# A Perceiver's two layers on one core: order of the roundings and gathers in the first mixture's block loop

**Profiler page.** The page is one execution under the profiler, slowest core; times in us unless marked ns, Lnnn a source line. Parts: engine busy times, 40 slices in busy tenths (PEclk is TensorE's granted clock), DMA queues, the critical chain, the costliest instruction groups (busy, mean ns, idle before and its releaser), DMA issues. The chain is left out here.

```text
span 1717.8 us, 39132 instructions
## 1 busy us (share of the span) xinstructions
PE 1551.5 (90%) x15530; PEld 1201.3 (70%) x15530; DVE 1208.2 (70%) x2441; ACT 772.0 (45%) x1792; POOL 612.4 (36%) x524
## 2 busy tenths in 40 slices
PE   6988989999988899999999697888889788999998
PEld 3444467545576689999999565566668688698997
DVE  4577879982067368888884535788779777578887
ACT  1232742121134344444443236777738622566664
POOL 2330200000021057666653423678548654112110
PEclk8897999999999999999999998999999989999999
DMA  9993049611032477556554872766300000001001
GB/s 297 314 320 94 1 158 213 133 41 44 0 111 93 141 247 242 197 189 221 199 186 113 248 233 99 233 197 189 118 25 1 16 28 4 13 8 38 25 7 50
DMA packets 151363, 218.43 MB, mean 127 GB/s; under 512 B 38352, under 2 KB 124752, under 8 KB 145296
## 3 DMA queue, kind: packets, MB, share of 16 engines
q1 hardware_dynamic: 115008, 107.80, 22.0%
q0 software_dynamic: 10368, 58.47, 10.4%
q10 hardware_dynamic: 25808, 49.68, 9.1%
HBM read 168.85 MB, written 47.05 MB: 126 GB/s over the span
## 5 line engine op out<-in xcount | busy, mean ns | idle before, releaser
L2045 DVE TENSOR_TENSOR f_hL<-f_hr,f_hH 128x512 fp32r<-128x512 f32 x92 | 137.8, 1550 | 43.5 <-ACT f_hH L1902 43.5
L321 PE MATMUL ps<-kv_ctx,kv_w 128*128 128x257 f32 x512 | 138.2, 407 | 21.9 <-PEq L1743 9.9
L2209 POOL TENSOR_TENSOR a_pr<-a_pr,a_inv 128x1028 f32<-128x1028 f32 x64 | 121.9, 1905 | 71.6 <-DVE a_inv L2321 71.4
L325 PE MATMUL ps<-kv_w,kv_ctx 128*128 128x256 f32 x512 | 127.9, 394 | 13.7 <-ACT kv_kv L345 13.7
L321 PEld LDWEIGHTS ps<-kv_ctx,kv_w 128*128 128x128 f32 x512 | 97.1, 202 | 44.3 <-issue 18.7
L325 PEld LDWEIGHTS ps<-kv_w,kv_ctx 128*128 128x128 f32 x512 | 97.6, 197 | 35.8 <-ACT kv_kv L345 22.0
L111 PE MATMUL ps<-f_xTH,f_w1H 128*128 128x256 f32 x368 | 105.8, 288 | 16.7 <-issue 15.1
L2297 ACT ACTIVATE a_pr<-ps,a_neg 128x257 f32<-128x257 f32 x256 | 117.6, 480 | 0.6 <-DVE a_neg L2340 0.6
L1556 POOL TENSOR_TENSOR b0m_pm<-b_dr,b_gates 128x256 f32<-128x256 f32 x16 | 13.2, 828 | 288.3 <-SPq L1520 259.3
L3190 DVE SCALAR_TENSOR_TENSOR x<-ps,g_gate,x 128x256 f32<-128x256 f32 x256 | 105.2, 475 | 0.0
L111 PE MATMUL ps<-f_w2H,f_hH 128*128 128x256 f32 x368 | 104.1, 283 | 0.0
(11 more groups left out here) (416 smaller groups left out, 4468.7 us busy)
## 6 DMA issues: line engine op xcount, KB each, us to landing
a_kv<-kv SPq DMA_DIRECT2D x64, 513.0 KB, 3.9
kv<-kv_kv ACTq DMA_DIRECT2D x53, 513.0 KB, 5.6
a_ctxT<-in_ctxT SPq DMA_DIRECT2D x32, 514.0 KB, 7.9
a_ctxR<-in_ctx SPq DMA_DIRECT2D x32, 512.0 KB
kv_ctx<-in_ctxT ACTq DMA_DIRECT2D x61, 257.0 KB, 3.6
outs<-f_yo SPq DMA_DIRECT2D x23, 256.0 KB, 2.3
a_vB<-vlast SPq DMA_DIRECT2D x16, 256.0 KB
kv<-f_kv ACTq DMA_DIRECT2D x5, 513.0 KB, 10.7
```

The source lines that it names most:

```text
L321: done = e.matmul(out[:, 0:NK], self.w[:, 0, c, cols(part)], ctx[:, c, :], start=(c == 0), stop=(c == DC - 1))
L325: done = e.matmul(out[:, cols(t, D)], ctx[:, c, cols(t)], self.w[:, 1, c, :], start=(c == 0), stop=(c == DC - 1))
L2045: e.tensor_tensor(h[1][:, j % 2, 2 * q:2 * q + 2, :], hr[:, q, :, :], h[0][:, j % 2, 2 * q:2 * q + 2, :].bitcast(F32), ALU.subtract).then_ ...
L2209: e.tensor_tensor(pr[:, b % RP, :, :], pr[:, b % RP, :, :], inv[:, b % 2, :].unsqueeze(2).to_broadcast([P, HG, NK]), ALU.mult).then_inc(*p ...
```

**Old kernel.**

- median of three runs: 1719.12 us
- the profiled execution, its own time: 1719.8 us
- its span in the profile: 1717.8 us
- granted TensorE clock, mean: 0.959 of full speed
- PE busy: 1551.5 us, 90%
- DVE busy: 1208.2 us, 70%
- ACT busy: 772.0 us, 45%
- POOL busy: 612.4 us, 36%
- the block loop of `experts_0`: about 626 to 927 us from the span's start

**Reference program.**

```
logits = jnp.einsum('btd,ed->bte', x, Wr)
probs = jax.nn.softmax(logits / TEMPERATURE, axis=-1)
topk_vals, topk_idx = jax.lax.top_k(probs, TOPK)
...
h = jax.nn.silu(jnp.einsum('btd,efd->btef', x, W1))
y = jnp.einsum('btef,edf->bted', h, W2)
out = jnp.einsum('bte,bted->btd', gate, y)
```

**Modification.** On POOL the two roundings come ahead of the two weight gathers, and gather1 ahead of gather2. On DVE low1 of the next block comes ahead of the four hL; for block 0, where `turned(1)` stands behind them, low1(1) stays behind the four hL. No instruction is added or removed, and no wait is edited.

```
@@ POOL, @block.gpsimd
                     if j + 2 < BLOCKS:
                         gather_rows(j + 2)
                     if j + 1 < BLOCKS:
-                        gather2(j + 1)
+                        high1(j + 1)
+                    high2(j)
                     if j + 2 < BLOCKS:
                         gather1(j + 2)
                     if j + 1 < BLOCKS:
-                        high1(j + 1)
-                    high2(j)
+                        gather2(j + 1)
@@ DVE, @block.vector
                 for j in range(BLOCKS):
                     if j and j + 1 < BLOCKS:
                         turned(j + 1)
+                        low1(j + 1)
                     for q in range(4):
...
-                    if j + 1 < BLOCKS:
-                        low1(j + 1)
                     if j == 0:
+                        low1(1)
                         turned(1)
                     low2(j)
```

**After the run.** About level: a run takes 0.4% less time than it did.

The changed kernel takes 1716.13 us in the median of 20 runs (1704.02 to 1722.82), the kernel before 1719.95 in 20 (1712.99 to 1726.27). The ratio is 0.996, with an interval of 0.9944 to 0.9976: 4 to 10 us faster, which is small but more than nothing. The two medians are 3.8 us apart, the means 5.8. The forecast was 9.0 us, 1710 in a range of 1700 to 1728. The profiled execution has a span of 1714.7 us.

A forecast was written before the change was run, and what follows sets the result against it. A 12.97 us turn over DVE and POOL bounds the loop, PE needing 12.03. At 12.65 a turn, low2(21) ends at 905.9 and PE leaves at 917.8, not 926.8: 9.0 us gained, 1710 us, range 1700 to 1728.

The forecast's parts named there:

- The bound: Block loop: a 12.97 us turn over DVE and POOL leaves PE, needing 12.03, idle ahead of hidden, 0.94 a block.
- the loss to the pair: PE's 12.03 us block against DVE and POOL's 12.65: 0.62 a block, so outputs waits for low2 from block 7.
- The turn of the pair: DVE and POOL, low2 to low2: serial sum with first row gather held, 12.58, with hand-offs 12.65 us.
- First blocks: Loop start: low2 of block 3 over at 678.2, crowded DMA included; PE has 2.6 us in hand over it.
- The chain by hand: First blocks on DVE and POOL: low2 over at 640.9, 652.3, 663.6, then 676.2 for block 3.
- The allowance for the DMA: First blocks: 2 us (0 to 4.8) for gathers landing later while the DMA engines are full.
- the turn of 11.35 us: First turns of DVE and POOL, from POOL's second row gather, +0.83, through roundings, low1 and four hL to low2.
- the tail: Loop end: from low2(21) at 905.9, low2(22) +6.1 and outputs(22) 5.76, together +11.9, so PE leaves at 917.8.
- The shift passes on whole: Behind the loop all hangs on the last store, so the 9.0 us gain passes on, less some tenths at most.
- A: Rival: gathers aren't held, PE alone sets the pace at 12.03 us a block; gain 18.0, 1701 us; chance 0.17.
- B: Rival: high2 waits for its late gather, 12.95 us a turn as now; gain 3.6, 1715.5 us; chance 0.23.
- C: Rival: gather1 still lands 7.7 us after issue, 14.1 a turn; 17 us later, 1736 us; chance 0.20.

The follow-up runs named there:

- e_split: The changed kernel with low2 in four instructions of 128 x 512; ratio 0.9917 to the kernel before.
- e_g1first: The changed kernel with both weight gathers ahead of the roundings again on POOL, gather1 first; ratio 0.9948 to the kernel before.
- e_split_g1first: The changed kernel with low1 and low2 in four instructions each and both weight gathers ahead of the roundings, gather1 first; 1700.37 us, ratio 0.9893 to before.
- e_pool: The kernel before with only POOL's new order, DVE's as before; five of six times 1737 to 1749 us, one 1711, no ratio given.

**Why the prediction was right, and where it was not.**

**The bound.** PE's idle ahead of hidden, up to 0.8 us in 20 stretches, went as told, and low2 was what came late next; PE's idle is now ahead of outputs. PE's own block was put at 12.03 us; where nothing holds it up it takes 11.95 (11.52 for the matmuls and 0.43 for the transposes, not 0.51), so the idle won back is 1.0 a block and the loss to the pair 0.7.

**The turn of the pair.** Forecast 12.65, measured 12.68 in the turn shown; from low2 of block 3 (over at 679.1) to that of block 21 (906.3) it is 227.2 in 18, 12.62 each. The order within it, held row gather included, is the forecast's. e_split shows the held row gather to be the term that decides between 12.6 and the 12.0 of most of its blocks.

**First blocks: the term that was mis-sized.** On the clock of before (1.8 us later), low2 of block 3 was over at 680.9. The chain by hand gave 676.2, and 2 us for the crowded DMA 678.2. It was 4.7 late, not 2. POOL in the first of these turns, and low1 on DVE:

```profile
637.60 2.50 POOL L1774 DMA_INDIRECT f_xg<-rows,f_token  x1 [0.30 <-issue]
640.40 0.95 POOL L1774 DMA_INDIRECT f_xg<-rows,f_token  x1 [0.30 <-issue]
643.10 1.90 POOL L1762 CAST f_w1H<-f_raw 128x2048 fp32r<-128x2048 f32 x1 [1.75 <-DMA f_raw<-in_L_ffn_W1T,f_wrow]
646.38 2.69 POOL L1768 CAST f_w2H<-f_raw 128x2048 fp32r<-128x2048 f32 x1 [1.39 <-DMA f_raw<-in_L_ffn_W2T,f_wrow]
...
645.03 2.29 DVE L1944 TENSOR_TENSOR f_w1L<-f_raw,f_w1H 128x2048 fp32r<-128x2048 f32 x1 [5.15 <-POOL f_w1H L1762]
```

The allowance for the DMA was about right: high1 stood 1.75 us for W1, which landed 9.8 us from issue, once. The waits of high2 for W2, 1.39 here and 1.29 in the next turn, cost nothing, since low1 ran until 647.3 and 660.1 and would have held high2 anyway. What was too small is the turn of 11.35 us, used twice. It has only the second row gather behind low2, 0.83. In both turns the first row gather was the held one, and the second stood behind it with 0.30 + 0.95: 1.25 us more each time, 2.5 of the 4.7. The remaining 0.4 us lies in hand-offs. So outputs waited from block 3 instead of 7. This accounts for the loop: 9.0 forecast, 6.5 measured in this trace, 2.1 of the 2.5 by low2(21) (908.0 against 905.9), 0.3 by the tail (12.2 us against 11.9).

**Behind the loop: the step that failed in this trace.** "The shift passes on whole" held to the last add of x (8.5 us earlier, PE out of the loop 8.3 earlier) and lost 4 us in the next stretch. The forecast gave the key and value work some tenths; the trace of before already showed ACT waiting 5.6 us for stores there, beside SP's loads. Whether the change itself costs this is open: three changed traces lie above all the others, but e_split, e_g1first and e_split_g1first have the same early end and no such cost. With the mean of the loops, 293.1 against 300.8, the gain is 7.7 us; the timed interval is 4 to 10.

**The rivals.** A, gathers not held: refuted by 2.50 against 0.95 in e_split. The Trainium skill's inference, on the page "SBUF — State Buffer", section "Who interferes with whom", that a tensor_tensor doesn't stall descriptor writing, doesn't stand in this kernel: that run turned the length of one tensor_tensor into the length of the hold. B, the wait moved whole: not here, W2's wait lay under high2's hold by low1; e_pool runs in a loop of that kind, held by low2. C, a slow gather1: it landed 5.7 us from issue, not 7.7.

**What to carry to other kernels.**

When an engine pair shares a resource, write a turn as one serial sum, and put into it each instruction of GpSimd that starts while DVE runs a two-operand instruction, gathers too: in this kernel it costs the rest of that instruction. If such a gather is on the turn, cut the long DVE instruction in pieces, or move the gather beside short ones; do it only there, since off the turn the pieces cost 0.5% here. Moving half of a pair of orders can be worse than either: measure both halves, and look which landing closes the loop.

**What the runs showed of the hardware.**

- A GpSimd gather is held by a DVE subtraction with both operands in SBUF until that ends; its own end comes 0.81 to 0.85 us later (0.95 alone; 2.50 behind 2.28 us; 0.95 where the same subtraction was in four). The low part of the turned rows, with one operand in PSUM, ran from 679.04 to 679.72 beside such a gather and didn't hold it: that one ended at 679.93, low2's end and 0.82.
- Two roundings back to back don't let a DVE subtraction in between them: hL stood through both (4.56 instead of 0.68 us, rows 6), low1, ready when the first was over, through the second (3.95 instead of 2.28), while with a gap of 0.44 us for a transfer between them it got in.
- Of two 1 MB gathers by index issued 1.2 to 1.5 us apart, the first lands in 5.5 to 5.8 us and the second in 7.7 to 8.1, whichever matrix it is (before, after and e_split, 755 to 796 us). In the first blocks of the changed kernel, beside the transfers of the key and value work, it was 9.8 and 11.5.
